# Column sums and mixing of the first batch one expert slot later, two single stores, two unread products at the start

### Which function is being tuned?

```python
x  = X                                   # (2, 1024, 256) float32, 2048 tokens
xn = layernorm(x)
# attention branch on layernorm(xn) * gamma + beta
Q, K, V = split(Xn @ W_in + b_in)
K, V = rotary(K), rotary(V)
A = sum over the tokens of a batch of (K / |K|) * (V / |V|)     # one row of 256 per batch
A = 0.5 * A + 0.5
attn = (A * Q) @ W_out + b_out + xn
# mixture of experts on xn: 16 experts, top 4, room for 128 tokens each
y = scatter-add over experts of (silu(g @ w_gate) * (g @ w_up)) @ w_down * weight   # g: gathered rows
shared = (silu(xn @ sw_gate) * (xn @ sw_up)) @ sw_down
out = x + attn + y + shared
```

### Which lines change?

For the first batch, `reduce_tokens` and `columns` move from slot 9 to slot 10, while `together` stays in slot 8. `mixing` moves from slot 11 to slot 12, with a wait for the shared expert's product whose bank it now follows, and `mix_hi`, `add_bout` and `mix_lo` move from slot 12 to 13. Nothing moves for the second batch. Tiles 14 and 15 are stored by a DMA each, the first as soon as it is ready. After the first two tiles are transposed, TensorE makes two float32 products into bank 4 that nothing reads.

```diff
-SUMS = {9: 0, 14: 1}
+TOGETHER = {8: 0, 13: 1}
+SUMS = {10: 0, 14: 1}
...
-            for sent in out_sent:
-                sp.wait_ge(sent, 16)
+            for k, sent in enumerate(out_sent):
+                sp.wait_ge(sent, 32 if k == 2 * GROUPS - 1 else 16)
...
                 silu(e)
-                if e == 12:
+                if e == 13:
                     mix_hi(0)
...
-            for t in range(2 * G, TILES, 2):
+            for t in range(2 * G, TILES - 2, 2):
                 act.wait_ge(half_done, t + 2)
                 act.dma_start(out_v[:, t:t + 2, :], sh[:, t:t + 2, :]).then_inc(out_sent[t // 2], 16)
+            for t in (TILES - 2, TILES - 1):
+                act.wait_ge(half_done, t + 1)
+                act.dma_start(out_v[:, t, :], sh[:, t, :]).then_inc(out_sent[-1], 16)
...
                 gated(e)
-                if e == 12:
+                if e == 13:
                     add_bout(0)
                     mix_lo(0)
...
-                if e + 1 in SUMS:
-                    together(SUMS[e + 1])
+                if e in TOGETHER:
+                    together(TOGETHER[e])
...
             pe.wait_ge(warm_set, 1)
-            for _ in range(WARM_UP):
-                nc.tensor.matmul(bank[0][:, 0:2 * P], warm[:, 0:P], warm, start=True, stop=True)
+
+            def keep_busy(n, dst):
+
+                for _ in range(n):
+                    nc.tensor.matmul(dst, warm[:, 0:P], warm, start=True, stop=True)
+
+            keep_busy(WARM_UP, bank[0][:, 0:2 * P])
...
             turn_one(0)
             turn_one(1)
+            keep_busy(2, bank[4][:, 0:2 * P])
             for t in range(TILES):
...
                 if FILL[e]:
                     unit(e)
-                if e == 11:
-
+                if e == 12:
+
+                    pe.wait_ge(sm_done, 8)
                     mixing(0, 0)
                     mixing(0, 1)
```

### Where does the old version spend its time?

The page is one execution under the profiler, slowest core; times in us unless marked ns, Lnnn a source line. Parts: engine busy times, 40 slices in busy tenths (PEclk is TensorE's granted clock), DMA queues, the critical chain, the costliest instruction groups (busy, mean ns, idle before and its releaser), DMA issues.

```text
span 159.8 us, 3089 instructions
## 1 busy us (share of the span) xinstructions
PE 148.5 (93%) x985; PEld 131.0 (82%) x985; DVE 109.5 (69%) x326; ACT 75.0 (47%) x226; POOL 90.3 (57%) x123
## 2 busy tenths in 40 slices
PE   7989869999999999999999999999999999999950
PEld 5667758999896889988889988897999887989940
DVE  0898999678867547878688778965886142493870
ACT  3043546695658976757377553472352254400000
POOL 8678789680427936856945983655533333221460
PEclk9999999999999999999999999999999999999996
DMA  5999989993004476655686757559482213338887
GB/s 142 327 354 346 443 344 351 338 311 41 2 8 104 128 247 156 186 86 148 188 204 117 159 162 193 125 158 272 75 172 29 19 21 33 33 33 265 261 280 249
DMA packets 25523, 28.40 MB, mean 178 GB/s; under 512 B 4258, under 2 KB 24579, under 8 KB 25476
## 3 DMA queue, kind: packets, MB, share of 16 engines
q1 hardware_dynamic: 21058, 22.76, 45.2%
q0 software_dynamic: 3072, 4.33, 16.3%
q10 hardware_dynamic: 1378, 1.12, 2.3%
HBM read 21.51 MB, written 8.79 MB: 190 GB/s over the span
## 4 chain that ended last, share of the span: by engine, by line
PE 52%; DMA 18%; DVE 14%; issue 6%; ACT 4%; POOL 1%; SPq 1%; POOLq 0%; DVEq 0%; ACTq 0%
DMA ysum<-eo,idx 10%; PE bank L245 9%; PE bank L1182 9%; PE bank L246 8%; PE bank L247 8%; DMA x_all<-ysum 5%; PE bank L1192 3%; PE bank L1193 3%; PE bank L1012 3%; DVE st L665 2%; DMA xg<-rows,idx 2%; PE bank L1171 2%; POOL xn_all L463 1%; DMA rows<-wd 1%; PE bank L1039 1%
## 5 line engine op out<-in xcount | busy, mean ns | idle before, releaser
L433 POOL DMA_INDIRECT ysum<-eo,idx x16 | 27.6, 1726 | 34.1 <-DMA ysum<-eo,idx 26.9
L245 PE MATMUL bank<-wkvr_s,xt_all 128*128 128x256 f32 (+1 forms) x96 | 29.2, 304 | 2.4 <-DVE xt_all L695 0.9
L247 PE MATMUL bank<-wkvr_s,xt_all 128*128 128x256 f32 (+1 forms) x96 | 27.1, 282 | 0.0
L246 PE MATMUL bank<-wkvr_s,xt_all 128*128 128x256 f32 (+1 forms) x96 | 27.1, 282 | 0.0
L1182 PE MATMUL bank<-xgt,wgu 128*128 128x128 f32 (+1 forms) x192 | 23.9, 274 | 0.0
L1182 PEld LDWEIGHTS bank<-xgt,wgu 128*128 128x128 f32 (+1 forms) x192 | 22.5, 187 | 0.2
L425 POOL DMA_INDIRECT xg<-rows,idx x16 | 17.4, 1088 | 7.7 <-issue 4.3
L245 PEld LDWEIGHTS bank<-wkvr_s,xt_all 128*128 128x128 f32 x96 | 18.1, 189 | 4.2 <-DVE xt_all L695 1.9
L245 PE MATMUL bank<-xt_all,sw_s 128*128 128x512 f32 (+1 forms) x48 | 20.8, 434 | 0.0
L246 PE MATMUL bank<-xt_all,sw_s 128*128 128x512 f32 (+1 forms) x48 | 19.0, 395 | 0.0
L247 PE MATMUL bank<-xt_all,sw_s 128*128 128x512 f32 (+1 forms) x48 | 18.9, 395 | 0.0
(11 more groups left out here) (165 smaller groups left out, 343.3 us busy)
## 6 DMA issues: line engine op xcount, KB each, us to landing
wgu<-in_w_gu SPq DMA_DIRECT2D x16, 368.0 KB, 3.2
rows<-xn_all SPq DMA_DIRECT2D x4, 512.0 KB, 7.4
wdn<-in_w_dn SPq DMA_DIRECT2D x16, 128.0 KB, 3.4
x_all<-ysum SPq DMA_DIRECT2D x4, 512.0 KB, 5.6
x_all<-in_x SPq DMA_DIRECT2D x3, 512.0 KB, 6.8
trg<-in_trig SPq DMA_DIRECT2D x1, 1024.0 KB, 5.8
out<-xn_all ACTq DMA_DIRECT2D x4, 256.0 KB, 2.9
out<-xn_all SPq DMA_DIRECT2D x4, 256.0 KB, 2.9
```

The source lines that it names most:

```text
L245: nc.tensor.matmul(dst, lt_hi, r_hi, start=start, stop=False)
L246: nc.tensor.matmul(dst, lt_hi, r_lo, start=False, stop=False)
L247: return nc.tensor.matmul(dst, lt_lo, r_hi, start=False, stop=stop)
L433: nc.gpsimd.indirect_dma_start(out=ysum, out_offset=bass.IndirectOffsetOnAxis(ap=idx[:, e:e + 1], axis=0), in_=eo[:, e % G, :], in_offset= ...
```

### How long did it take before?

| what | value |
|---|---|
| time, median of 3 runs | 165.84 us (161.82, 165.84, 166.83) |
| time of the profiled execution | 161.56 us |
| its span in the profile | 159.8 us |
| granted TensorE clock, mean of the span | 0.992 of full speed |
| PE busy | 148.5 us (93%) |
| VectorE (DVE) busy | 109.5 us (69%) |
| ScalarE (ACT) busy | 75.0 us (47%) |
| GpSimd (POOL) busy | 90.3 us (57%) |
| chain that ended last | PE 52%, DMA 18%, DVE 14%, issue 6%, ACT 4% |
| of it, indirect DMA into `ysum` | 10% |
| of it, reading `ysum` back | 5% |

### What was predicted before the run?

It took the scatters into ysum, not TensorE, to set the end. Terms of 0 to +0.4, 0 and 0 to -0.3 us meant no change from the profiled 161.56 us; placed between earlier timed levels at 163.6 us, range 160.8 to 167.0.

### Faster or slower?

New time over old: 1.0085, so slower.

The changed kernel takes 164.08 us (median of 32 runs, 163.53 to 168.27). The kernel before, in the same series, takes 164.31 us (32 runs, 161.82 to 166.99). Its runs scatter upward by up to 5 us, so the comparison leaves out every run that is over 1.5% above the fastest of its kernel (16 of the 32 before, 1 of the 32 after), and by it the ratio is 1.0085, 95% interval 1.0061 to 1.0109, though the medians over all runs differ by 0.2 us the other way. So compared, the change made the kernel 0.85% slower, about 1.4 us. The forecast was no change.

A forecast was written before the change was run, and what follows sets the result against it.

The forecast's parts named there:

- the scatters' slack: Results lie ready some 4 to 5 us before their scatters into ysum, so up to 2 us of TensorE's lateness costs nothing.
- The wait for the columns in slot 10: Slot 10, without a shared unit: TensorE waits for VectorE's columns before the next transposes, an estimated 1 us of new stall.
- The mixing's work in slot 13: VectorE's and ScalarE's mixing work enters slot 13 ahead of the second batch's sums and may hold their reduction another 1 us.
- The products: At the start, two unread products fill the 0.71 us gap before the first value product; 0 to 0.4 us lasts.
- The stores: In the tail, single stores let tile 14 leave one mix earlier, but GpSimd's last adds end the chain: 0 to 0.3 us won.
- The rival for slower: Stalls in slots 11 and 14 exceed the slack; last applied tiles and stores become the end, about 168 us; chance 0.08.

### Why was the prediction wrong?

It forecast no change, at 163.6 us with a range of 160.8 to 167.0. The median of 164.08 us lies in the range, but the kernel is 0.85% (0.61 to 1.09%) slower.

**The main cause.** The moves took work out of places where it covered a latency of ScalarE and VectorE, on a TensorE that had no room. The applied tiles, and VectorE's last mixes and stores behind them, became late enough to be the end. With the sums, the mixing and its split back in their slots, and only the unread products and single stores left of the change, the kernel is at 0.9962 of the time before (0.9921 to 1.0004); with all of it, at 1.0085.

Two waits share the loss. In slot 10 TensorE waits for VectorE's columns, since it has no shared unit to make meanwhile. In slot 12 it needs the middle tile of slot 11's shared unit. Before, that tile was ready at 115.03 us and TensorE came to it at 115.40, with 1.73 us of mixing products made in between; without them it comes too early, unless it is already late. This is how much later than before TensorE stood behind each, by the starts of the transposes of slots 12 and 13 and of the applied tiles (before: 112.28, 116.82 and 140.74 us; the 1.73 us that left slot 11 are added to the first column):

| kernel | late after slots 10 and 11 | added in slot 12 | added up to the applied tiles | sum | median time |
|---|---|---|---|---|---|
| the changed one (its profile has the lower clock) | 2.87 | 0.06 | 0.56 | 3.49 | 164.08 |
| the same, slot 10's wait filled with unread products | 1.35 | 0.53 | 0.55 | 2.43 | 163.93 |
| the same, the sums put back into slot 9 | -0.18 | 2.49 | 0.56 | 2.87 | 164.19 |

Whichever wait was taken away, the other grew, and the three medians lie within 0.3 us. So in the changed kernel slot 10 is the larger piece; the 1.79 us wait of slot 12 is what stands behind it.

**The step that failed: "Both are under the scatters' slack ... so up to 2 us of TensorE's lateness costs the end about nothing."** The chain did end over the scatters and GpSimd's adds, but a second path ended next to it: TensorE's applied tiles, VectorE's last mixes, the last stores. In the profile before, VectorE's last mix ended at 154.68 us and GpSimd's last add at 155.66, so this path had a slack of 1 us (0.73 by the landings of the last stores, 158.43 and 159.16), and not of 2 to 5. The slack was read at the scatters, which is right for an expert's result (in the changed kernel's profile results still lay ready 1.6 us or more before each of the last six scatters), but everything behind the slots follows TensorE directly. In the changed kernel's profile the last mixes came 3.45 us later, the last scatter 0.71 us, and the span grew by 3.3 us. The plainest proof is the changed kernel with the first batch's sums written to a bank of their own, so that slot 10 has no wait: its last scatter started 0.55 us earlier than in the kernel before, and it was 1.57% slower.

**The wait for the columns in slot 10: right, and a little small.** It was put at 1 us. It measured 1.46 us in the changed kernel and 1.42 us with the sums alone moved, and the kernel with the sums alone moved was 0.78% (0.41 to 1.15%) slower. In that kernel's profile the applied tiles were 1.08 us late, but the last scatter was 0.96 us late as well and the end was GpSimd's, so how much of the 0.78% is the wait's stays open.

**The mixing's work in slot 13: half seen.** The prediction counted VectorE's and ScalarE's part, up to 1 us at the second reduction. With the split alone moved on top of products and stores the wait was 0.33 us and the applied tiles came 0.99 us later; the kernel was 0.56% slower, in a profile whose last scatter was 1.68 us late too. It did not count TensorE's part, the products leaving slot 11, at all.

**The pieces don't add.** Sums alone cost 0.78%, split and mixing with the sums in slot 9 cost 1.28%, and all together cost 0.85% (the last against a kernel before that scattered more, so these are compared only roughly). The two waits hide each other. The middle tile that slot 12 needs does not come sooner because TensorE is early: it was ready at 115.82 us with the sums put back, where ScalarE could begin on it at 110.63, and at 115.39 with slot 10's wait filled, where ScalarE began at 112.16. VectorE had first waited for GpSimd's token weights (until 110.46 and 110.15 us) and then had other instructions queued. So where slot 10 holds TensorE up, the wait of slot 12 shrinks from 1.79 us to 0.25 us where slot 10's wait was filled, and to none in the changed kernel's profile, where TensorE came to it at 116.54 and it was ready at 116.44. Taking the wait of slot 10 away won nothing for that reason (1.0157 with the sums in a bank of their own, 1.0128 with the sums put back). How much of the 0.85% belongs to each can't be said; undoing only one of them doesn't mend it.

**The products: right. The stores: right alone, but not behind a late VectorE.** They were given 0 to 0.4 and 0 to -0.3 us. The first value product started at 10.02 us instead of 10.10, and alone the two measured 0.9962, within its interval of no change. But from VectorE's last mix to the last landing it took 4.47 to 4.52 us in every profile with single stores, and 3.75 and 3.92 us in the two with pairs. Where VectorE's path is the end, as in the changed kernel, that is a cost of 0.6 to 0.7 us, by an estimate from these rows; the changed kernel with paired stores was not run.

**The rival for slower** had the right path, the stalls adding up until the applied tiles and stores are the end, but at 168 us where 164.08 was measured. It put the condition at the scatters' slack, though; in the changed kernel's profile that was not used up, and the path to the end had only 1 us of its own.

What stays open is why the kernel before scatters from 161.8 to 167.0 us where the changed one mostly keeps to 163.5 to 165.6. The unread products are not shown to be the reason, since with the single stores, and nothing else of the change, they left a spread of 161.6 to 165.0. Open too is why the last scatter came 0.96 to 2.61 us late in three of the profiles (sums alone, split alone, sums put back), where the experts' results were not what it waited for.

### What carries over to other kernels?

When a piece of work is moved on an engine that is busy all the time, ask first what latency of other engines it was covering where it stood, and what wait shows there without it; 1.73 us of products left a wait of 1.79 us. Slack read from the chain that ended last holds only for that chain: look for the second path to the end and subtract the two end times, here 1 us. And where another engine sets the moment at which a wait ends, lateness picked up ahead of it is absorbed: taking away the earlier wait only shows the later one, so undo both before judging either.

### What did the runs show of the hardware?

A wait of 1.4 to 1.8 us was sometimes followed by the lower clock level: behind 1.46 us (changed kernel) and 1.80 us (sums in another bank) the granted clock fell to 0.50 and 0.60 for some microseconds; behind 1.79 us (sums put back) and 1.42 us (sums alone) it stayed at 1.00. With products in the wait it stayed at 1.00 too, which one execution does not show to be their doing. The Trainium skill, TensorE: Matmul & The Clock Gate, section "What's actually happening", says that the array's clock has two levels, 1.2 and 2.4 GHz, and that recent activity decides between them; the 0.50 and 1.00 of these rows agree. The same kind of wait had it one time and not another, so it is a term of single executions.

GpSimd's four last adds took 4.66 us in the changed kernel, where two of VectorE's adds of 128x1024 fell into them:

```profile
154.50 1.27 DVE L993 TENSOR_TENSOR xn_all<-xn_all,x_all 128x1024 f32<-128x1024 f32 x1
```

Before, VectorE's adds were over at 152.33 us and the four took 2.60. The Trainium skill, SBUF — State Buffer, section "Who interferes with whom", has it that VectorE and GpSimd share a pair of SBUF ports under an exclusive lock, and that a VectorE instruction with two SBUF inputs contends with a GpSimd instruction that reads SBUF. The trace agrees: 2.06 us more for GpSimd against 2.5 us of VectorE's adds, which stayed at 1.22 and 1.27 us. It did not reach the end here: the last store behind GpSimd's adds landed at 161.90 us, the last behind VectorE's mixes at 162.63.

A store of one tile kept ScalarE's queue longer than a store of two: the last one took 1.20 to 1.22 us to issue in the six profiles with single stores, the last pair 0.38 us in the two with pairs. What makes it longer is not shown.
